# The order of VectorE's work in a two-layer convolution, attention and mixture-of-experts kernel

## The edit

On VectorE the tents' difference (`apart`) of the next tile is issued at step 1 of the first-layer pass, ahead of gathered group 3, where it stood at the end of step 2; ScalarE's part of it gets the name `tents` and stays at the end of step 2. Gathered group 1 goes behind the attention's `scores`, and group 2 goes ahead of `weights`. In the second-layer pass products 9, 10 and 11 go ahead of closing (`close`) and of the convolution's residual add (`project`), and products 14 to 16, with TensorE's sums 12 to 14, go ahead of the router's transpose and of the norm of the attention's input (`qkv("norm")`). No instruction is added or removed. Before the loop ScalarE's call is renamed likewise.

```diff
 def beside_second(e):
     if e == 0:
+        dense("make", i, range(9, 11))
         if qk:
             close(u0_before, 0, i - 2)
         if ends:
             conv("turn", i - 1, i - 1 + PLEAD if placed else last)
         dense("sum", i, range(7, 9))
         dense("copyA", i)
-        dense("make", i, range(9, 11))
     if e == 1:
+        dense("make", i, range(11, 12))
         if ends:
             conv("project", i - 1)
             route("stats", 0, i - 1)
-        dense("make", i, range(11, 12))
...
     if e == 3:
+        dense("make", i, range(14, 17))
+        dense("sum", i, range(12, 15))
         if ends:
             route("turn", 0, i - 1, u0_before)
         if qk:
             qkv("norm", i - 2)
-        dense("make", i, range(14, 17))
-        dense("sum", i, range(12, 15))
...
             attend("queries", i - 3, i - 2, i)
-        conv(1, i)
     if e == 7:
         if att:
             attend("scores", i - 3)
+        conv(1, i)

 def beside_first(e):
     if e == 0:
         if e1:
             close(u1, 1, i - 4)
+        conv(2, i)
         if att:
             attend("weights", i - 3)
         if val:
             values("turn", i + LEAD, i - 1 if ends else None)
-        conv(2, i)
     if e == 1:
+        if tents:
+            dense("apart", i + 1)
         if att:
             attend("turn", i - 3)
...
         conv(4, i)
         if tents:
-            dense("apart", i + 1)
+            dense("tents", i + 1)
...
 # ScalarE
 def dense(part, t, ks=(), before=None):
     s = dense_s.step
-    if part == "apart":
+    if part == "tents":
```

More of the change, by code:

```diff
@@ L1212, in _ @@
                 places(part, 1)
-            dense("apart", 0)
+            dense("tents", 0)
             a.wait_ge(const_in, CONSTS)
```

## What the kernel has to compute

```
x = x + deform_conv(ln(x))   # 8 groups x 9 sampled points; 4 corners each, weighted
x = x + moe_0(ln(x))         # top-1 of 8 experts, 128 -> 512 -> 128, with a capacity
x = x + local_attention(ln(x))  # 8 heads, 7 x 7 window, softmax, projection
x = x + moe_1(ln(x))
```

## Where the time went without the edit

| what | value |
|---|---|
| time, median of 3 runs | 2835.03 us (2828.27 to 2840.31) |
| profiled execution, its time / its span | 2832.58 us / 2830.5 us |
| TensorE matmul busy | 2265.8 us (80%) |
| VectorE busy | 2137.1 us (76%) |
| ScalarE busy | 1244.5 us (44%) |
| GpSimd busy | 1663.7 us (59%) |
| mean granted TensorE clock, share of full speed | 0.892 |
| chain that ended last | TensorE 35%, VectorE 31%, issue 17%, ScalarE 10% |

### One profiled run, no edit

How to read it: one execution, slowest core, us unless ns; L and a number is a source line. 1 busy time by engine, 2 the same in 40 slices (tenths; PEclk the granted TensorE clock), 3 DMA queues, 4 the chain that set the end, 5 groups by cost and what they waited for, 6 DMA issues and landing times.

```text
span 2830.5 us, 55380 instructions
## 1 busy us (share of the span) xinstructions
PE 2265.8 (80%) x17088; PEld 2127.1 (75%) x17088; DVE 2137.1 (76%) x4147; ACT 1244.5 (44%) x3704; POOL 1663.7 (59%) x1797
## 2 busy tenths in 40 slices
PE   1578788878888878888888888888888888888787
PEld 1377777877777877777777778787777778877787
DVE  5588787787877787877778877778887878787622
ACT  1223344444444444444444444444444444544455
POOL 3677776575555576555566555567666666676100
PEclk6778799999899998899989989998989999999889
DMA  8422221122221122221122222112111111111000
GB/s 195 115 57 58 63 67 52 49 63 55 54 54 48 48 61 57 53 54 51 51 55 58 53 55 54 47 52 61 51 51 51 49 50 50 47 55 52 18 18 7
DMA packets 220276, 158.65 MB, mean 56 GB/s; under 512 B 149994, under 2 KB 187516, under 8 KB 220124
## 3 DMA queue, kind: packets, MB, share of 16 engines
q0 software_dynamic: 55296, 113.36, 13.8%
q1 hardware_dynamic: 163804, 43.50, 7.0%
q10 hardware_dynamic: 1024, 0.26, 0.0%
HBM read 138.67 MB, written 18.04 MB: 55 GB/s over the span
## 4 chain that ended last, share of the span: by engine, by line
PE 35%; DVE 31%; issue 17%; ACT 10%; SPq 2%; DVEq 2%; DMA 2%; ACTq 0%
PE N L1355 9%; DVE made L914 8%; PE Z L1448 7%; PE Y L1458 6%; DVE got L996 6%; ACT hid L1257 4%; ACT prob L1293 3%; PE N L1364 3%; DVE summed L999 2%; PE N L1510 2%; PE N L1520 2%; DVE tent L893 1%; SPq L657 1%; ACT tent L1181 1%; DVE prob L1131 1%
## 5 line engine op out<-in xcount | busy, mean ns | idle before, releaser
L773 POOL DMA_INDIRECT got<-patches,ranks x1728 | 1647.8, 954 | 925.5 <-issue 490.8
L1458 PE MATMUL Y<-w,hid 128*128 128x128 f32 x4096 | 615.3, 298 | 265.9 <-ACT hid L1257 265.9
L1257 ACT ACTIVATE hid<-Z,b 128x128 f32<-128x128 f32 x2048 | 581.7, 369 | 489.6 <-PE Z L1448 479.7
L1458 PEld LDWEIGHTS Y<-w,hid 128*128 128x128 f32 x4096 | 554.0, 210 | 286.3 <-ACT hid L1257 277.9
L1355 PE MATMUL N<-ident,made 128*128 128x128 f32 x4608 | 639.3, 296 | 113.1 <-DVE made L914 110.3
L914 DVE TENSOR_TENSOR made<-held,tent 128x1024 f32<-128x1024 f32 x576 | 676.3, 1217 | 34.2 <-PE N L1355 16.9
L1355 PEld LDWEIGHTS N<-ident,made 128*128 128x128 f32 x4608 | 575.8, 155 | 150.0 <-DVE made L914 146.1
L1448 PE MATMUL Z<-xt_m,w 128*128 128x128 f32 x4096 | 576.5, 288 | 37.4 <-DMA xt_m<-cold_T 37.4
L1448 PEld LDWEIGHTS Z<-xt_m,w 128*128 128x128 f32 x4096 | 539.1, 205 | 51.2 <-DMA xt_m<-cold_T 26.0
L999 DVE TENSOR_REDUCE summed<-got 128x32 f32<-128x1152 f32 x192 | 413.4, 2153 | 6.6
L996 DVE TENSOR_TENSOR got<-got,held 128x1152 f32<-128x1152 f32 x192 | 258.6, 1347 | 3.6
(11 more groups left out here) (204 smaller groups left out, 2307.9 us busy)
## 6 DMA issues: line engine op xcount, KB each, us to landing
got<-patches,ranks POOLq DMA_INDIRECT x1728
vwin<-vpad SPq DMA_DIRECT2D x320, 40.0 KB
patches<-arena SPq DMA_DIRECT2D x92, 96.0 KB
w<-in_L_ffn_w SPq DMA_DIRECT2D x2, 2048.0 KB
patches<-got SPq DMA_DIRECT2D x38, 96.0 KB, 3.1
vpad<-vt SPq DMA_DIRECT2D x128, 16.0 KB
out<-X SPq DMA_DIRECT2D x32, 64.0 KB, 1.6
xt_m<-cold_T ACTq DMA_DIRECT2D x64, 4.0 KB
```

What stands on the lines that cost most here:

```text
L773: pool.indirect_dma_start(out=got[:, q, j * PATCH:(j + 1) * PATCH], out_offset=None, in_=table, in_offset=bass.IndirectOffsetOnAxis(ap=ran ...
L1257: ins = a.activation(hid[:, e % 2, c, :], Z[e % 2][:, c * P:(c + 1) * P], ACT.Relu, bias=b1[n][:, e * FC + c:e * FC + c + 1])
L1458: ins = pe.matmul(Y[:, 0:D], hid[:, e % 2, c, :], w2[n][:, e * FC + c, :], start=False, stop=(e == E - 1 and c == FC - 1))
```

## On the chip

Run time went down by 2.8%.

With the change the kernel takes 2754.72 us (median of 4 runs, 2752.13 to 2759.1) against 2835.46 us before (median of 4 as well): ratio 0.9719, 95% interval 0.9693 to 0.9744, so about 80 us or 2.8% less. The profiled execution's span went from 2830.5 to 2754.9 us. Lines of the kernel after are two higher than before (L893 is L895, and so on).

The account below looks back on a forecast made before the run. The prediction took VectorE as the bound where the change acts: 2.6 - 1.5 + 1.1 + 0.5 = 2.7 us a slot, cut to 1.8, over 29 slots about 52 us, giving 2783 us, range 2735 to 2832.

Parts of the forecast that it names:

- VectorE's order binds where the change acts: In each 84 us slot VectorE is the bound there, with ScalarE and TensorE queueing behind it in program order.
- The tents' difference, priced at 1.1 us a slot: First-layer pass: issuing the difference one step sooner takes away VectorE's 36.0 us wait for finished tents, 1.1 us a slot.
- off VectorE's chain: After the tents, ScalarE returns to the experts about 3 us sooner, which was given no gain for VectorE.
- Groups 1 and 2, priced at 2.6 us won and 1.5 us lost a slot: Around the softmax: the groups fill VectorE's 2.62 us wait; later weights make it wait some 1.5 us for the value projection.
- The products, priced at 0.5 us a slot: Second-layer pass: norm and reciprocal no longer stand before product 14, for which TensorE waits; 0.5 us a slot.
- waits that reappear: Allowance on the summed gain: 2.7 us a slot cut to 1.8, over 29 slots.
- The other side: Transposes wait behind group 2, TensorE idles, projection and residual add slip, say 1 us a slot: 2865 us; slower by over 0.5%: 0.14.

## Review

### Why the prediction was right in direction and range, and small in size

**The main cause.** The kernel became 80 us faster because the tents' difference moved one step up. That move alone gave 62 us (2767.3 us, ratio 0.9767); the whole change without it took 2846.98 us, 0.6% slower than the kernel before. The other parts nearly cancelled: gathered group 1 behind the softmax maxima gave 66 us when moved alone, the reordered products 14 us, and group 2 ahead of the normalised weights cost more than group 1 gave (both groups together made the kernel 32 us slower). The change without group 1 was not run. ScalarE no longer stands 5 us in every slot waiting for the difference (166.6 us in all, 6.9 after), so VectorE no longer waits for the tents (36.0 to 2.4 us) and less for the square root of the router's norm, which ScalarE computes after them (38.8 to 22.9 us).

**VectorE's order binds where the change acts: borne out by the runs, with one end open.** VectorE's busy time stayed (2137.1 and 2139.6 us), so its waits had to fall with the span (607.7 to 532.6 us); that alone proves nothing. TensorE's wait for the experts' hidden values, far the larger row (265.9 us before, 65.0 after), was not what the time followed: moving groups 1 and 2 alone took 95 us off that wait and made the kernel 32 us slower. Nor does the time follow TensorE's busy time, though that fell by the same 76 us as the span in the whole change: group 1 moved alone left it as it was (2266.1 us) and took 66 us off the kernel, and group 2 put back left it at 2190.5 us and took off another 76. For the tents' move itself it stays open how much went by way of a faster TensorE: with that move alone TensorE's busy time fell by 32 us and its idle time by 29. Of VectorE's waits, those for ScalarE fell by 52 us and those for TensorE by 11.

**The tents' difference, priced at 1.1 us a slot: too small by half.** The price counted VectorE's wait for the finished tents and nothing else. Over 29 slots that is 32 us, and the move alone gave 62. What failed is that the prediction called ScalarE's earlier return to the experts "off VectorE's chain": the same ScalarE queue holds the root that VectorE waits for, and that wait fell by 21 us with the move alone.

**Groups 1 and 2, priced at 2.6 us won and 1.5 us lost a slot: the sign was wrong.** Moved alone, they made the kernel 32 us slower, 1.1 us a slot, where 1.1 us was to be won. The gain was sized rightly: the wait at the exponentials fell by 78 us, 2.7 us a slot. The normalised weights did come about 1 us later (in the whole change 12.3 us after the router's small work that precedes the scores, 11.3 us before; 0.40 us of the difference is a new wait ahead of the score add; 0.9 us was forecast). The loss was mis-sized: with both groups moved alone VectorE's waits grew by 57 us for the value projection, 38 us for the attended values and 12 us at the score add, 3.7 us a slot. In one slot these were 2.99 us for the projection and 0.60 us for the attended values, and even with the tents' difference standing in the gap 1.73 and 0.76 us. The prediction named the first wait and missed the other two. It also credited both groups with one gain. Group 1 alone covers the exponentials: moved alone it gave 66 us (2766.45 us). Group 2 ahead of the weights then has no wait left to fill and delays them by its 3.5 us; with group 2 put back behind the weights, and all else as changed, the kernel took 2678.77 us, 76 us less than the change itself.

**The products, priced at 0.5 us a slot: right in size, partly by luck.** That makes 15 us over 29 slots; moved alone they gave 14 us (2815.79 us). The wait that was meant, for TensorE's sum of the dense samples, fell by 13 us (127.5 to 114.2). Other waits of VectorE, which had no price, shrank by 25 us in some places and grew by 24 in others.

**The sum.** 2.7 us a slot was cut to 1.8 "for waits that reappear". The measured 2755 us lie inside the range of 2735 to 2832, below the 2783 forecast. The whole gave 2.8 us a slot (80 us over 29), so the uncut sum was close, by luck: the tents were priced too low, the groups too high, and a gain that no term held made up the rest. The parts don't add: alone they sum to 62 - 32 + 14 = 44 us. Of the other 36 us the waits give this account: the difference, 1.35 us of work, fills part of the gap that group 2 leaves, and with it in place VectorE's wait for the value projection is 27 us shorter and that for the attended values 12 us. Without group 2's move the parts add nearly: 62 + 66 + 14 = 142 us, and the kernel with group 2 put back gained 151.

**The other side,** transposes that wait behind group 2, was a true mechanism: TensorE's wait for the normalised weights rose from 19.3 to 161.7 us. It happened in every slot, and what the tents and group 1 gave was more.

### What to carry to other kernels

On an engine that works in order, the place of an instruction has two prices: what it keeps waiting behind it, and what gap it fills where it stands. Before moving work ahead of a step that starts a long chain on another engine, add up what is left to fill that chain's length; here about 7.65 us were set by TensorE, and 3.5 us of filler moved ahead of them cost 76 us over the kernel. When an engine stops waiting at one point, follow its own queue further: the next result that it delivers can come sooner as well; here it gave 21 us beside the first wait's 34.

### What the runs showed of the hardware that had not been expected

VectorE loses 3.6 to 3.8 us at each of the 18 turns of the kernel's first slot loop (tiles 4 to 22), and only 0.35 to 0.38 us at the 6 turns of its second loop (tiles 23 to 29), which runs nearly the same slot: the profile counts 124 instructions of VectorE in it instead of 127. The idle ahead of the first instruction after a turn waited for nothing that the profile shows. One turn of each loop in the kernel before:

```profile
1463.17 0.23 DVE L1067 TENSOR_SCALAR fin<-acc 128x128 f32<-128x128 f32 x1 [3.81 <-issue]
...
2206.02 0.23 DVE L1067 TENSOR_SCALAR fin<-acc 128x128 f32<-128x128 f32 x1 [0.35 <-issue]
```

Another first instruction doesn't change it: after the change the first product, at 1421.37 us, has 3.71 us ahead of it, and the sum is 68.7 us after 68.1. The Trainium skill, "Runtime: NRT & Kernel Launch", section "Instruction fetch mechanics", says that a taken branch to a target outside the instruction window makes the sequencer fetch it before it goes on; that would fit the first loop, and the second only if its target lay inside the window. What sets the two loops apart was not tested, so it isn't shown.

ScalarE's square root for the router's norm takes 0.20 us, and a load of an activation table of 1.28 us stands before it (63 of 64 times in the kernel before). In one slot of that kernel the load ran from 1439.77 to 1441.05 us while VectorE sat idle for the root until 1441.29 us, 0.76 us in all.

TensorE's granted clock dropped to the lower of its two levels (0.50, 1.2 GHz) after it had idled. Stretches of one slot of the kernel before, 1417.54 to 1445.54 us, without the third (columns: stretch and length, busy us of each engine with instruction counts, granted clock, DMA share, GB/s):

```profile
1417.54:1424.54 7.00, 4.46 (x18) 4.04 (x19) 4.27 (x7) 5.47 (x25) 5.26 (x6) 0.50 0.22 63
1424.54:1431.54 7.00, 7.00 (x51) 6.79 (x50) 6.63 (x7) 2.10 (x7) 5.39 (x6) 0.80 0.56 111
...
1438.54:1445.54 7.00, 6.92 (x37) 6.92 (x38) 6.17 (x7) 3.86 (x10) 5.25 (x6) 0.59 0.18 53
```

The first drop follows TensorE's 5.22 us wait behind the softmax, the second its 3.25 us wait behind the tents. The kernel after keeps the first and has lost the second:

```profile
1377.09:1384.09 7.00, 1.35 (x7) 1.32 (x8) 6.73 (x10) 1.55 (x8) 5.47 (x6) 0.55 0.20 55
1384.09:1391.09 7.00, 7.00 (x46) 6.82 (x45) 4.61 (x6) 2.82 (x9) 5.42 (x6) 0.72 0.58 112
1391.09:1398.09 7.00, 5.83 (x47) 5.29 (x45) 6.36 (x10) 4.89 (x13) 5.22 (x6) 1.00 0.18 50
1398.09:1405.09 7.00, 5.10 (x43) 4.66 (x43) 6.82 (x8) 4.61 (x8) 5.18 (x6) 1.00 0.17 53
```

In this slot a weaker drop (0.81 at 1433.09 to 1440.09 us) follows later, which the slot at 1281.93 us hasn't. The stretch of about 7.65 us from the weights to the attended values lies in the first drop: TensorE was granted 0.66 to 0.67 there before, after, and with both groups moved alone, so that length holds for this clock. In their profiled executions all three kernels with the difference a step sooner were granted 0.904 to 0.919 on the mean, the five others 0.880 to 0.892. The time did not follow: group 1 alone (0.888) took 2766.45 us, the difference alone (0.904) 2767.3 us. How much of the difference's 62 us the clock gave was not separated.

The Trainium skill, "Perfetto Trace Analysis", section "Optimization Strategies", advises that when the matmul engine idles for others, the engines that block the critical path be made faster. The trace agrees where TensorE's idle time is taken in all, and not by its largest wait: of two kernels with 171 us of TensorE waiting for hidden values, the one with 501 us of idle time in all was 66 us faster than before, and the one with 604 us was 32 us slower (565 us before). It doesn't hold for the change itself, which left that idle time at 565 us and made the kernel 80 us faster.
